# Attention kept transposed, batch 0 first, the experts unrolled to 32 steps, biases and seven downs as split fp32r products

## What was changed

- The attention works on scores with head and key on the partitions and tokens along the row. Per batch there are four score products of 128x512, each of which contracts over 32 rows (four heads); the maximum over 32x32 blocks is subtracted by an fp32r product (`shift`); denominators and values come from products with an output of 32 partitions each, that need no transposed probabilities. Batch 0's denominators come in two halves of 256 columns.
- x is added in PSUM for batch 0, and its second normalisation reads PSUM.
- Batch 0 goes through routing first; batch 1's values, division, combine, normalisation and routing are placed among batch 0's expert steps.
- The experts run as 32 unrolled steps: batch 0's 16 experts, then batch 1's 16. A down comes three steps behind its up products, before it was two.
- All weights stay in SBUF; the high and low parts of w1 are made once, by ScalarE and GpSimd. In 11 steps `upper` moves from VectorE to ScalarE, as two activations.
- The bias term is one fp32r product with high and low parts stacked in the rows. Seven of batch 1's downs (n = 16, 18, ..., 28) are three fp32r products, for which ScalarE makes the high and VectorE the low part.

```diff
+STEPS = B * E
+ON_SCALAR = (0, 2, 3, 4, 6, 7, 10, 11, 20, 24, 28)
+SHIFTS = (0, 1, 3, 2, 4, 5, 6, 7)
+GH, GH2, GL = SQ, 2 * SQ, 3 * SQ
+THREE = tuple(range(E, STEPS - 3, 2))
...
 @block.gpsimd
...
+    def spread_maximum(n):
+        b, g = divmod(n, G)
+        pool.wait_ge(mx_made, n + 1)
+        if b:
+            pool.wait_ge(shifted_psum, SHIFTS.index(g) + 1)
+        nc.gpsimd.tensor_tensor(mxd[:, g].rearrange("p (n t) -> p n t", t=SQ),
+                                mx[:, b, g].unsqueeze(2).to_broadcast([P, NB, SQ]),
+                                par("token_mask").unsqueeze(1).to_broadcast([P, NB, SQ]),
+                                ALU.mult).then_inc(mxd_pool, 1)
...
+    def split(e):
+        if e % Q == 0:
+            pool.wait_ge(w1_in[e // Q], 16)
+        pool.wait_ge(w1h_made, e + 1)
+        nc.gpsimd.tensor_tensor(w1_of(w1l, e), w1_of(w1_sb, e), w1_of(w1h, e).bitcast(FP32),
+                                ALU.subtract).then_inc(w1l_made, 1)
...
 @block.vector
...
     def maximum(n):
-        dve.wait_ge(scores_psum, n + 1)
-        nc.vector.tensor_reduce(mx[:, n // T, n % T], SC[n % T][:].rearrange("p (h k) -> p h k", h=H),
-                                AX.X, ALU.max).then_inc(mx_made, 1)
-    def less_maximum(n):
+        b, g = divmod(n, G)
+        dve.wait_ge(scores_psum, b + 1)
+        nc.vector.tensor_reduce(mx[:, b, g], SC[b][g][:].rearrange("p (n t) -> p n t", t=SQ),
+                                AX.X, ALU.max, apply_transpose=True).then_inc(mx_made, 1)
+    def spread_maximum(n):
+        b, g = divmod(n, G)
         dve.wait_ge(mx_made, n + 1)
-        nc.vector.tensor_tensor(sd[:, n // T, n % T].rearrange("p (h k) -> p h k", h=H),
-                                SC[n % T][:].rearrange("p (h k) -> p h k", h=H),
-                                mx[:, n // T, n % T].unsqueeze(2).to_broadcast([P, H, KV]),
-                                ALU.subtract).then_inc(sd_made, 1)
-    def divide(n):
-        dve.wait_ge(pv_psum, n + 1)
-        pv = PT[n % 2][:, 0:H * VW].rearrange("p (h d) -> p h d", h=H)
-        nc.vector.reciprocal(rs[:, n // T, n % T], pv[:, :, HD]).then_inc(rs_made, 1)
-        dve.wait_ge(rs_made, n + 1)
-        nc.vector.tensor_tensor(on[:, n // T, n % T].rearrange("p (h d) -> p h d", h=H), pv[:, :, 0:HD],
-                                rs[:, n // T, n % T].unsqueeze(2).to_broadcast([P, H, HD]),
-                                ALU.mult).then_inc(on_made, 1)
...
+    def low_down(h):
+        dve.wait_ge(w2h_made, h + 1)
+        at = slice(h * Q, (h + 1) * Q)
+        nc.vector.tensor_tensor(w2l[:, at], w2_even[:, at], w2h[:, at].bitcast(FP32), ALU.subtract
+                                ).then_inc(w2l_made, 1)
+    def low_product(n):
+        i = THREE.index(n)
+        dve.wait_ge(sgh_made, i + 1)
+        if i >= 2:
+            dve.wait_ge(down_done, THREE[i - 2] + 1)
+        nc.vector.tensor_tensor(sgl[i % 2][:], sg[n % NS][:], sgh[i % 2][:].bitcast(FP32),
+                                ALU.subtract).then_inc(sgl_made, 1)
...
+    def step(n):
+        if n in ON_VECTOR:
+            upper(n)
+        if n - 1 in LATE:
+            gated(n - 1)
+        product(n - 1)
+        if n - 2 in THREE:
+            low_product(n - 2)
+        if n not in LATE:
+            gated(n)
     nc.vector.memset(warm[:], 0.0).then_inc(warm_set, 1)
+    moments(0, 0, 2)
+    variances(0)
+    moments(0, 2, 4)
+    variances(1)
     normalise(0)
     normalise(1)
+    moments(1, 0, 4)
+    variances(2)
     keys(0)
+    keys(1)
     value_blocks()
     normalise(2)
+    for n in range(G):
+        maximum(n)
+    spread_maximum(3)
+    for n in range(G, 2 * G):
+        maximum(n)
+    invert(0)
     divide(0)
     divide(1)
+    for i in range(2):
+        moments_2(i)
+        variances_2(i)
     renormalise(0)
+    renormalise(1)
+    base_variances(0)
     low_part(0)
+    low_part(1)
     dve.wait_ge(rows_in, 32)
     choose(0)
+    find(0)
     dve.wait_ge(b1p_made, 1)
     weigh(0)
+    upper(1)
+    invert(1)
+    gated(0)
+    product(0)
+    divide(2)
+    gated(1)
+    step(2)
+    residual_1()
+    step(3)
+    moments_2(2)
+    variances_2(2)
+    base_variances(1)
+    step(4)
+    step(5)
+    low_down(0)
+    step(6)
+    low_part(2)
+    low_down(1)
+    step(7)
+    step(8)
     choose(1)
+    step(9)
+    find(1)
+    step(10)
     weigh(1)
+    for n in range(11, STEPS):
+        step(n)
...
 @block.scalar
...
     def exponential(n):
+        b, g = divmod(n, G)
+        act.wait_ge(shifted_psum, SHIFTS.index(n) + 1)
+        nc.scalar.activation(pr[:, b, g], SC[b][g][:], ACT.Exp, scale=SCALE).then_inc(pr_made, 1)
...
+    def upper(n):
+        i = ON_SCALAR.index(n)
+        act.wait_ge(hb_psum, n + 1)
+        if n >= NS:
+            act.wait_ge(pg_made, n - NS + 1)
+        nc.scalar.activation(bt[n % NS][:], HB[n % 2][:], ACT.Relu, bias=lmb[:, n % E:n % E + 1],
+                             scale=-1.0).then_inc(below_made, 1)
+        act.wait_ge(below_made, i + 1)
+        nc.scalar.activation(bt[n % NS][:], bt[n % NS][:], ACT.Relu, bias=two_l[:], scale=-1.0
+                             ).then_inc(above_made, 1)
+    def high_down(h):
+        act.wait_ge(ov_psum, B)
+        act.wait_ge(den_psum, 3)
+        act.wait_ge(w2_in[2 * h], 16)
+        act.wait_ge(w2_in[2 * h + 1], 16)
+        at = slice(h * Q, (h + 1) * Q)
+        nc.scalar.copy(w2h[:, at], w2_even[:, at]).then_inc(w2h_made, 1)
+    def high_product(n):
+        i = THREE.index(n)
+        act.wait_ge(sg_made, n + 1)
+        if i >= 2:
+            act.wait_ge(down_done, THREE[i - 2] + 1)
+        nc.scalar.copy(sgh[i % 2][:], sg[n % NS][:]).then_inc(sgh_made, 1)
...
 @block.tensor
...
+    def scores(b):
+        pe.wait_ge(kbd_made, b + 1)
+        pe.wait_ge(q_made, 2 * (b + 1))
         if b:
+            pe.wait_ge(vbd_made, 1)
+        for g in range(G):
+            rows = slice(g * GD, (g + 1) * GD)
+            last = nc.tensor.matmul(SC[b][g][:], KBD[rows, b].rearrange("p j k -> p (j k)"), qT[rows, b],
+                                    start=True, stop=False, skip_group_check=True)
+        last.then_inc(scores_psum, 1)
+    def shift(n):
+        b, g = divmod(n, G)
+        if n == 0:
+            pe.wait_ge(less_made, 1)
+        if n == 3:
+            pe.wait_ge(mxd_dve, 1)
+        else:
+            pe.wait_ge(mxd_pool, n + 1 if b == 0 else n)
+        nc.tensor.matmul(SC[b][g][:], LESS[:].rearrange("p j k -> p (j k)"), mxd[:, g], start=False, stop=True,
+                         skip_group_check=True).then_inc(shifted_psum, 1)
+    def first_denominator(g, i):
+        pe.wait_ge(keys_made, 1)
+        pe.wait_ge(pr_made, max(3 if i else 2, SHIFTS.index(g) + 1))
+        inst = nc.tensor.matmul(FIRST_DEN[i][g * GD:(g + 1) * GD, HALVES[i]],
+                                KEYS[:].rearrange("p j d -> p (j d)"), pr[:, 0, g, HALVES[i]],
+                                start=True, stop=True)
+        if g == SHIFTS[G - 1]:
+            inst.then_inc(den_psum, 1)
+    def denominator(g):
+        pe.wait_ge(pr_made, B * G)
+        inst = nc.tensor.matmul(DEN[g * GD:(g + 1) * GD, :], KEYS[:].rearrange("p j d -> p (j d)"),
+                                pr[:, 1, g], start=True, stop=True)
+        if g == G - 1:
+            inst.then_inc(den_psum, 1)
+    def values(b, g):
+        pe.wait_ge(pr_made, B * G if b else G)
+        inst = nc.tensor.matmul(OV[b][g * GD:(g + 1) * GD, :], VBD[:, b, g].rearrange("p j d -> p (j d)"),
+                                pr[:, b, g], start=True, stop=True)
+        if g == SHIFTS[G - 1 + b * G] - b * G:
+            inst.then_inc(ov_psum, 1)
...
+    def bias_term(b):
...
+        nc.tensor.matmul(ACC[b][:], b2x[:], gX[:, b], start=True, stop=False, skip_group_check=True)
...
+    def down(n, last=False):
+        b, e = divmod(n, E)
+        if b == 0 and e % Q == 0:
+            pe.wait_ge(w2_in[e // Q], 16)
+        if n in THREE:
+            i = THREE.index(n)
+            pe.wait_ge(w2l_made, e // (2 * Q) + 1)
+            pe.wait_ge(sgh_made, i + 1)
+            nc.tensor.matmul(ACC[b][:], w2h[:, e // 2], sgh[i % 2][:], start=False, stop=False,
+                             skip_group_check=True)
+            nc.tensor.matmul(ACC[b][:], w2l[:, e // 2], sgh[i % 2][:], start=False, stop=False,
+                             skip_group_check=True)
+            pe.wait_ge(sgl_made, i + 1)
+            nc.tensor.matmul(ACC[b][:], w2h[:, e // 2], sgl[i % 2][:], start=False, stop=False,
+                             skip_group_check=True).then_inc(down_done, 1)
+            return
         pe.wait_ge(sg_made, n + 1)
-        if b == 0:
-            pe.wait_ge(w2_in[s], q * 16 + 16)
-        nc.tensor.matmul(ACC[b][:], w2s[s][:], sg[j % NS][:], start=False, stop=last,
+        nc.tensor.matmul(ACC[b][:], w2_sb[:, e], sg[n % NS][:], start=False, stop=last,
```

(258 more changed lines are left out.)

845 lines of the change are left out of this document (396 added, 449 removed).

## What the kernel has to compute

```python
def xattn(x, context, Wq, bq, Wk, bk, Wv, bv, Wo, bo):
    q = x @ Wq.T + bq
    k = context @ Wk.T + bk
    v = context @ Wv.T + bv
    ...
    attn = softmax(einsum('bihd,bjhd->bhij', q, k) * SCALE, axis=-1)
    out = einsum('bhij,bjhd->bihd', attn, v)
    ...
    return out @ Wo.T + bo

def ffn(x, norm_scale, wg, bg, w1, b1, w2, b2):
    xn = xf * rsqrt(mean(xf * xf, axis=-1) + EPS) * norm_scale
    vals, idx = top_k(xn @ wg + bg, K)
    gates = softmax(vals, axis=-1)
    gate_full = einsum('tke,tk->te', one_hot(idx, E), gates)
    h = einsum('th,ehd->etd', xn, w1) + b1[:, None, :]
    a = minimum(h[..., ::2], LIMIT)
    b = clip(h[..., 1::2], -LIMIT, LIMIT)
    s = a * sigmoid(ALPHA * a) * (b + 1.0)
    y = einsum('eti,eih->eth', s, w2) + b2[:, None, :]
    return x + einsum('eth,te->th', y, gate_full)

x = x + xattn(layernorm(x), context, ...)
x = x + ffn(layernorm(x), ...)
```

## Baseline

| | |
|---|---|
| time, median of 3 runs | 121.91 us (121.89 to 122.6) |
| profiled execution, its own time | 121.89 us |
| its span in the profile | 120.1 us |
| TensorE matmul (PE) busy | 112.6 us, 94% |
| VectorE (DVE) busy | 103.6 us, 86% |
| ScalarE (ACT) busy | 53.6 us, 45% |
| GpSimd (POOL) busy | 17.3 us, 14% |
| granted TensorE clock | 1.0 of full speed throughout |

### Profiler output for the unedited kernel

How to read it: one execution, slowest core, us unless ns; L and a number is a source line. 1 busy time by engine, 2 the same in 40 slices (tenths; PEclk the granted TensorE clock), 3 DMA queues, 4 the chain that set the end, 5 groups by cost and what they waited for, 6 DMA issues and landing times.

```text
span 120.1 us, 1876 instructions
## 1 busy us (share of the span) xinstructions
PE 112.6 (94%) x489; PEld 75.7 (63%) x490; DVE 103.6 (86%) x248; ACT 53.6 (45%) x96; POOL 17.3 (14%) x34
## 2 busy tenths in 40 slices
PE   6998999999879799999999999999999999999980
PEld 2462477798667585757667667667667667667630
DVE  0799998749769998998999889999989999998990
ACT  4150595455173899865352244352243342334300
POOL 0419970000906300000000000000000000001300
PEclk9999999999999999999999999999999999999999
DMA  3889500000000003208974554134653144100202
GB/s 85 260 252 290 236 0 3 5 0 0 0 0 0 0 5 99 87 18 257 259 252 145 158 186 130 35 136 147 177 173 115 38 147 143 38 0 0 87 0 87
DMA packets 8742, 12.16 MB, mean 101 GB/s; under 512 B 1264, under 2 KB 4352, under 8 KB 8736
## 3 DMA queue, kind: packets, MB, share of 16 engines
q1 hardware_dynamic: 8448, 11.78, 32.2%
q10 hardware_dynamic: 288, 0.31, 0.7%
HBM read 11.50 MB, written 0.59 MB: 101 GB/s over the span
## 4 chain that ended last, share of the span: by engine, by line
PE 74%; DVE 15%; issue 3%; DMA 2%; POOL 1%; ACT 1%; DVEq 0%; ACTq 0%; POOLq 0%
PE bank L947 20%; PE bank L920 11%; PE bank L918 11%; PE bank L919 11%; PE bank L819 6%; PE bank L798 4%; PE bank L810 3%; DMA x_sb<-in_x 2%; DVE xl L382 2%; PE bank L911 2%; DVE sg L526 2%; PE bank L902 1%; POOL rstd L311 1%; PE bank L853 1%; DVE stats L371 1%
## 5 line engine op out<-in xcount | busy, mean ns | idle before, releaser
L696 ACT ACTIVATE ge<-bank,b_sb 128x512 f32<-128x512 f32 x32 | 21.9, 687 | 37.5 <-PE bank L920 37.5
L918 PE MATMUL bank<-xh,w1h 128*128 128x512 f32 x64 | 37.0, 577 | 0.0
L947 PE MATMUL bank<-sg,w2s 128*128 128x512 f32 x62 | 31.8, 594 | 0.0
L503 DVE TENSOR_SCALAR bt<-bank,b1p 128x512 f32<-128x512 f32 x32 | 23.9, 748 | 4.3 <-PE bank L920 4.3
L920 PE MATMUL bank<-xh,w1l 128*128 128x512 f32 x64 | 25.2, 394 | 0.0
L919 PE MATMUL bank<-xlo,w1h 128*128 128x512 f32 x64 | 24.9, 389 | 0.0
L526 DVE SCALAR_TENSOR_TENSOR sg<-ge,pg 128x512 f32<-128x512 f32 x31 | 21.6, 697 | 0.3
L511 DVE SCALAR_TENSOR_TENSOR pg<-bt,gates 128x512 f32<-128x512 f32 x30 | 20.5, 683 | 0.0
L919 PEld LDWEIGHTS bank<-xlo,w1h 128*128 128x128 f32 x64 | 12.1, 189 | 8.2 <-issue 6.7
L918 PEld LDWEIGHTS bank<-xh,w1h 128*128 128x128 f32 x64 | 12.1, 188 | 8.1 <-DVE bt L503 6.3
L947 PEld LDWEIGHTS bank<-sg,w2s 128*128 128x128 f32 x62 | 11.4, 188 | 3.9 <-DVE sg L526 0.8
(11 more groups left out here) (102 smaller groups left out, 124.3 us busy)
## 6 DMA issues: line engine op xcount, KB each, us to landing
gates<-gate_rows SPq DMA_DIRECT2D x28, 256.0 KB, 3.7
w_sb<-in_w SPq DMA_DIRECT2D x4, 512.0 KB, 5.6
w2s<-in_w SPq DMA_DIRECT2D x16, 64.0 KB, 2.4
x_sb<-in_x SPq DMA_DIRECT2D x2, 128.0 KB, 2.9
x_sb<-in_x SPq DMA_DIRECT2D x1, 256.0 KB, 3.5
out<-o_sb SPq DMA_DIRECT2D x1, 256.0 KB, 2.0
out<-o_sb SPq DMA_DIRECT2D x2, 128.0 KB, 1.8
cx<-in_ctx ACTq DMA_DIRECT2D x1, 160.0 KB, 3.0
```

The lines of the kernel that those rows point to most:

```text
L503: nc.vector.tensor_scalar(bt[j % NS][:], HB[j % 2][:], b1p[:, bass.ds(e, 1)], LIMIT + 1.0, ALU.add, ALU.min).then_inc(bt_made, 1)
L696: nc.scalar.activation(ge[j % NS][:], HA[j % 2][:], ACT.Gelu_apprx_sigmoid, bias=b1_sb[:, bass.ds(e, 1)]).then_inc(ge_made, 1)
L918: nc.tensor.matmul(dst[:], w1h[s][:, cols], xh[:, b], start=True, stop=False)
L947: nc.tensor.matmul(ACC[b][:], w2s[s][:], sg[j % NS][:], start=False, stop=last, skip_group_check=True).then_inc(down_done, 1)
```

## Expected

It took gapless TensorE from 42 us, and before that both batches' attention chain, as the bound. 121.9 - 6 - 1.2 - 1.6 + 2 + 0.5 = 115.6 us, about 1 us less for fewer gaps: 114.6 us, range 110.5 to 120.

## On the chip

Run time went down by 9.8%.

The changed kernel takes 110.12 us (median of 4 runs, 110.03 to 110.44) against 122.09 us for the kernel before on the same chip (121.89 to 122.6); the ratio is 0.9019 with a 95% interval of 0.8983 to 0.9055. A run more than 1.5% above the fastest of its kernel, which shows a lower granted clock, counts in the medians and ranges given here but not in the ratios and their intervals.

A forecast was written before the change was run, and what follows sets the result against it.

The forecast's parts named there:

- TensorE bounds the kernel: Expert steps: TensorE has no gaps from 42 us, a step 2.23 us, VectorE busy 18.83 of 20 us beside it.
- The four products overlap: Attention: 24 products in six groups; four at once take 5.2 us, otherwise 20.6 us; overlap taken as likelier.
- the strongest way to a slower kernel: Attention: a group's products run one after another, TensorE gets back 15.4 us, total 125 us; slower by over 1%: 0.09.
- Batch 0's input "at 28 us instead of 33.94, 6 us earlier": Before the first up product: batch 0 alone first, gated expert input at 28 us, an estimate, 6 us earlier.
- Batch 1's work costs about 2.5 us between the steps: Expert steps: batch 1's values and combine add some 2 us, VectorE's fitting in of statistics and choice about 0.5 us.
- 2.8 us saved in downs and biases: TensorE: seven downs as three products each save 1.2 us, two bias terms at 0.23 us save 1.6 us.
- 1 us of fewer gaps: While batch 0's gates are made: fewer gaps should give about another 1 us.
- Seven split downs save 1.2 us: Seven downs of 0.86 us become three products of 0.23 us each, 1.2 us less.
- The end, from the last up product to the output, stays: Kernel's end, from the last up product to the output: no change in time.

## Review

### Why the prediction was right in direction and wrong in size

**Main cause.** The kernel went from 122.09 to 110.12 us mainly because the attention's products were cut to 32 rows or 32 columns of the array, so that four of them run at once: a group of four takes 1.14 us, and with as many products made to use the full array it takes 3.67 us and the kernel 121.84 us, the time of the kernel before (ratio 0.9997). The second cause is the order, batch 0 alone first. With batch 1's attention moved ahead of batch 0's second normalisation the kernel took 117.60 us, and 116.53 us with warm-up products in TensorE's gaps as well. With both taken back it took 129.44 us, the sum of the two losses within 0.5 us.

**TensorE bounds the kernel: right.** It was busy 94% of the span before and after and 40.00 of the 40 us from 60 to 100 us, with 0.23 us an up product in both.

**The four products overlap: right.** The prediction took it as the likelier case that four products of a quarter of the array run at once, and called the opposite the strongest way to a slower kernel, with 125 us. Measured with the full array it was 121.84 us. A group over the full array took 3.67 / 1.14 = 3.2 times as long for the four score products over 32 rows each, and 3.70 / 1.07 = 3.5 times for the four denominator products with outputs of 32 partitions. The Trainium skill, TensorE: Matmul & The Clock Gate, Part 3, gives 3.07 for four row tiles of 512 columns; the trace agrees roughly, with 3.2. The Trainium skill, TensorE: Matmul & The Clock Gate, Why this matters for your kernels, says that a product over 32 rows takes as long as one over 128 and the gain is in the concurrency. The trace agrees, with a median record of 0.62 us for a score product over 32 rows and of 0.59 us for one over 128 rows in the full-array kernel.

**Batch 0's input "at 28 us instead of 33.94, 6 us earlier": the step that failed.** ScalarE finished it at 24.00 us, 9.9 us earlier, and the first up product started at 24.81 instead of 36.04 us, 11.2 us earlier. The prediction reasoned with the order alone. It had sixteen score and value stages of 0.86 us, 13.8 us, becoming 5.2 us of overlapped groups, but this saving of 8.6 us is in no term of its sum; TensorE's time in the attention counts only in its rival (15.4 us, of which about 10 on the path). The 28 us were an estimate, not added up from rows. The full-array kernel shows what the overlap was worth: its first up product came at 35.79 us, 11.0 us later than with the overlap and only 0.25 us earlier than before. The order alone, without the overlap, did not bring the rewritten kernel's experts forward. Reckoned afterwards, a sum with this term at 11.2 instead of 6 us, and without the further 1 us for fewer gaps, is 121.9 - 11.2 - 1.2 - 1.6 + 2.5 = 110.4 us; that it comes so close is partly luck, as the 1.2 us for the downs did not reach the time.

**Batch 1's work costs about 2.5 us between the steps, against 2.8 us saved in downs and biases and 1 us of fewer gaps: right as a sum, not in each part.** From the first up product to the last downs the time fell by 0.86 us, forecast was 1.3 us. From 24 to 60 us TensorE lacked work for only 0.5 us.

**Seven split downs save 1.2 us: wrong in the end.** The prediction counted three products of 0.23 us instead of 0.86 us, seven times. TensorE's steps are shorter by that (2.10 against 2.25 us), but the kernel with these downs in float32 took 109.79 us against 110.12 us, no difference beyond the intervals. The count of TensorE alone left out the splits of the weights, which made the way from the first up product to step 14 0.6 us longer (36.42 against 35.82 us), and some 0.7 us outside the span (last section).

**The end, from the last up product to the output, stays: right.** From the start of the last up product to the end of the span it took 7.03 us (100.47 to 107.5), before 6.83 us (113.27 to 120.1).

### What to carry to other kernels

Where one engine is busy for nearly the whole span, take the time that a change removes from it as the first estimate and then look for waits that swallow it, rather than guess a new start time: here, of the 15.2 us that the overlap takes off TensorE, 11.7 us came through. Count with it what the other engines must do for the saving: splitting seven downs took 1.1 us off TensorE and nothing off the time. Before rearranging a layout, look for products that fill a quarter of the array and place them in different rows or columns. A dependent chain of one half of the data is best run alone and early, and the other half's chain laid between steps that have work for every engine; its passes cost 4.8 us of VectorE, but put ahead of the first half's normalisation they delayed it by 7.0 us, as nothing stood ready to fill two waits of 0.68 and 1.25 us.

### What the runs showed of the hardware

- The overlap of four float32 products of 128x512 holds for four outputs of 32 partitions as well as for four inputs of 32: 1.07 to 1.14 us a group, 3.60 to 3.70 us over the full array.
- With batch 1's attention moved ahead of batch 0's second normalisation, TensorE had two gaps of 2.04 and 2.52 us with 1.16 us of work between them, and the granted clock went from 1.00 to 0.50 in the second; it stayed there until after 36 us, though TensorE had been busy without a gap since about 30 us. With eight and ten warm-up products in the gaps it stayed at 1.00 in the profiled run, while two of the four runs had a mean of 0.985. With only the scores over the full array it fell to 0.50 too, for about 3 us from 30 us on, where TensorE's gaps in the 15 us before were at most 0.51 us. The price of the fall behind the two gaps was 1 to 2 us of a 117.60 us kernel: with the clock down the first up product started at 32.15 us and the first down at 41.43 us, with the warm-ups at 31.51 and 39.73 us.
- Time less span was not the same for all kernels. It was 1.75 to 1.84 us in 20 runs of the kernel before and 1.78 to 1.83 us in the four with float32 downs, but 2.43 to 2.55 us in the four of the changed kernel and 2.42 to 2.57 us in the 26 of the five others that keep the seven split downs. What lies in these 0.7 us outside the span no view shows; it stays open. They eat the 0.5 us that the split downs save inside it.
